# A Mamba block with a mixture of experts on one core: another order of loads, front, norms, scatters and gathers, and four C products inside the loop on VectorE

## What was changed

Ahead of the loop: all loads of weights go through SyncE's queue in one order, without the wait ahead of the load of the seven other batches; the first batch's norm is shared between ScalarE and VectorE; the fold of the convolution into the weights is done by halves; the table of functions is loaded after the norm; TensorE issues 24 idle matmuls first, instead of 28, and 7 more before the first spread; B of the first unit is loaded by halves; the shifts of the seven other batches are computed ahead of the loop. In the loop: the decays are made 2 steps ahead, not 3; the front's, norms', experts', gathers' and output's statements stand in another order within the step, and some at other steps; scatters come one step sooner and behind the C product; C products of steps 56, 217 and 226 join step 41 on VectorE.

```diff
-LEAD = 3
+LEAD = 2
 LATE = 2
-CLEAR = 8
-WARM = 28
+CLEAR = 4
+WARM, WARM_PAUSE = 24, 7
-C_ON_DVE = (41, LAST - 2, LAST - 1)
+C_ON_DVE = (41, 56, 217, 226, LAST - 2, LAST - 1)
...
-        return s0 + NSTEP + (11, 12, 12, 12, 10, 13, 13, 11)[k]
-    return s0 + (8, 8, 17, 22, 4, 22, 22, 17)[k]
+        return s0 + NSTEP + (12, 12, 12, 12, 10, 13, 13, 11)[k]
+    return s0 + (8, 8, 17, 21, 4, 23, 24, 17)[k]
...
         def sync_program(e):
             e.dma_start(cols[:, 0:NCOL], col_vectors).then_inc(in_front, 16)
+            e.dma_start(w_x[:, :, :, :], x_wT).then_inc(in_w, 16)
+            e.dma_start(w_dt[:, :, :], dt_wT).then_inc(in_w, 16)
+            e.dma_start(A_sb[:, :, :, :], A_log).then_inc(in_w, 16)
+            e.dma_start(x_rest, x[KB * P:, :].rearrange("(n p) h -> p n h", p=P)).then_inc(in_all_x, 16)
             e.dma_start(cst[:, P:], consts[:, P:]).then_inc(in_back, 16)
+            e.dma_start(outw_t, out_w).then_inc(in_out, 16)
...
             e.dma_start(flat_cwb[:, n:], conv_wT[n:].unsqueeze(0).broadcast_to([P, n])).then_inc(in_back, 16)
-            e.wait_ge(in_rest, 112)
-            e.dma_start(x_rest, x[KB * P:, :].rearrange("(n p) h -> p n h", p=P)).then_inc(in_all_x, 16)
...
-                for v in fronts(m, -6):
+                for v in fronts(m, -4, -4):
                     load_pair(v, 1)
...
         def tensor_program(e):
+            x_proj(0)
+            dt_proj(0, 0)
+            dt_proj(0, 1)
+            e.wait_ge(in_out, 64)
             for d in range(2):
...
-            x_proj(0)
-            dt_proj(0, 0)
-            dt_proj(0, 1)
+            for _ in range(WARM_PAUSE):
+                e.matmul(in_b[:, 0, 0:P], ones[:, :], ones[:, :], start=True, stop=True)
...
         # in the loop of TensorE, behind the gate and up matmuls of the experts' tiles now:
+                for v in fronts(m, -10, -10):
+                    dt_proj(v, 0)
+                for v in fronts(m, -9, -9):
+                    dt_proj(v, 1)
+                for b in gathers(m, 6):
+                    if b < NB - LATE:
+                        final_mm(b)
+                if m >= 9 and m - 9 < LAST - 4 and (m - 9) % 4 == 0:
+                    u2, s2 = divmod(m - 9, NSTEP)
+                    sum_states(u2, s2 // 4, 1)
...
+                for v in fronts(m, -8, -8):
+                    z_proj(v, 0)
+                for v in fronts(m, -7, -7):
+                    z_proj(v, 1)
...
         def vector_program(e):
+            shifts(1, NB - 1)
             for m in range(STEPS):
                 u, s = divmod(m, NSTEP)
-                if m == 2:
-                    shifts(1, NB - 1)
...
         def gpsimd_program(e):
+                for h in range(2):
+                    for v in fronts(m, (-8, -4)[h], (-8, -4)[h]):
+                        delta_du(v, h)
                 if m < LAST and m not in C_ON_DVE:
...
+                for c in range(NB):
+                    for k in range(KB):
+                        if R0 + 6 + (20 * c + 5 * k) // 8 == m:
```

More of the change, by code:

```diff
@@ L43, with front_step, fronts @@
 NCOL = 14
[L49 to L55, removed]
+def front_step(v, even, odd):
+    return NSTEP * v + (odd if v % 2 and v > 1 else even)
+def fronts(m, even, odd):
+    return [v for v in range(1, UNITS) if front_step(v, even, odd) == m]
 def turns(m, k):
@@ L63, in ln_step @@
 def ln_step(c, part):
-    return 3 * c + (-3, 0, 2, 2, 3, 4, 5)[part]
+    return (0, 3, 6, 9, 12, 15, 18, 21)[c] + (-3, 0, 2, 2, 3, 4, 5)[part]
 def norms(m, part):
@@ L238, in mamba_moe_kernel @@
         out_dbc = sem("out_dbc")
-        in_bc = sems("in_bc", 2)
+        in_half, in_bc = sems("in_half", 2), sems("in_bc", 2)
         in_pair = sems("in_pair", NP)
@@ L300, in wait_gated, with wait_bc @@
                 e.wait_ge(dve_gated, 1)
+        def wait_bc(e, v):
+            if v == 0:
+                for h in range(2):
+                    e.wait_ge(in_half[h], 16)
+            e.wait_ge(in_bc[v % 2], 32 * (v // 2 + 1) - (16 if v % 2 == 0 else 0))
         def du_slot(v, h):
@@ L351, in load_bc @@
                 if v == 1:
-                    e.wait_ge(dve_win, 4)
+                    e.wait_ge(dve_win, 6)
                 if v >= 2:
@@ L355, in load_bc @@
                     wait_c(e, NSTEP * (v - 1) - 1)
-                for dst, row in ((B_rep, DR), (C_rep, DR + DS)):
+                if v == 0:
+                    for h in range(2):
+                        e.dma_start(B_rep[:, 0, RH * h:RH * h + RH, :].rearrange("p r t -> p (r t)"),
+                                    dbc_d[0, DR:DR + DS, :].rearrange("(g r) t -> g (r t)", g=G)
+                                    [:, h * RH * L:(h + 1) * RH * L].unsqueeze(0).broadcast_to([DD, G, RH * L])
+                                    ).then_inc(in_half[h], 16)
+                for dst, row in ((B_rep, DR), (C_rep, DR + DS))[0 if v else 1:]:
                     e.dma_start(dst[:, k, :, :].rearrange("p r t -> p (r t)"),
@@ L397, in sync_program @@
                     load_again(b)
-                for v in fronts(m, -10):
+                for v in fronts(m, -10, -10):
                     store_dbc(v)
-                for v in fronts(m, -9):
+                for v in fronts(m, -9, -9):
                     load_bc(v)
-                for v in fronts(m, -7):
+                for v in fronts(m, -7, -7):
                     load_pair(v, 0)
-                for v in fronts(m, -6):
+                for v in fronts(m, -4, -4):
                     load_pair(v, 1)
-                for v in fronts(m, -2):
+                for v in fronts(m, -2, -2):
                     load_pair(v, 2)
@@ L424, in sync_program @@
                 for c in range(NB):
-                    if R0 + 6 + 20 * c // 8 == m:
+                    if R0 + 5 + 20 * c // 8 == m:
                         e.wait_ge(out_xn, 16 * (c + 1))
@@ L492, in turn_x @@
                 if b == 0:
+                    e.wait_ge(dve_xn2, 1)
                     e.wait_ge(in_front, 64)
@@ L505, in in_proj @@
                     pass
-                elif h and v:
+                elif h and not v:
+                    e.wait_ge(dve_win, 2)
+                elif h:
                     e.wait_ge(act_xin, 2 * v - 1)
@@ L510, in in_proj @@
                     if v == 0:
-                        e.wait_ge(dve_win, 2)
+                        e.wait_ge(dve_win, 1)
                 elif v:
                     if v == 1:
-                        e.wait_ge(dve_win, 4)
+                        e.wait_ge(dve_win, 6)
                     e.wait_ge(act_z, 2 * (v - 1) + 2)
@@ L525, in z_proj @@
                 if v == 0:
+                    e.wait_ge(dve_win, 3)
                     e.wait_ge(act_first, h + 1)
@@ L537, in x_proj @@
                 if v == 0:
-                    e.wait_ge(in_rest, 112)
+                    e.wait_ge(in_w, 48)
                 for h in range(2):
@@ L594, in bias_mm, with base_mm @@
                          start=True, stop=False, skip_group_check=True)
-            def residual_mm(b):
+            def base_mm(b, i):
                 e.wait_ge(in_base, 32 * (b + 1))
[L599 to L602, removed]
+                mm = e.matmul(F[:, :], ident, (x_in, xn_in)[i][:, :, :].rearrange("p k h -> p (k h)"),
+                              start=False, stop=False, skip_group_check=True)
+                if i:
+                    mm.then_inc(pe_base, 1)
             def experts_mm(b):
@@ L656, in tensor_program @@
                     spread_du(v, k // 2)
-                for v in fronts(m, -11):
+                for v in fronts(m, -11, -11):
                     x_proj(v)
@@ L682, in tensor_program @@
                         i.then_inc(pe_up, 1)
[L683 to L686, removed]
                 if m == 0:
@@ L689, in tensor_program @@
                     z_proj(0, 1)
-                for v in fronts(m, -16):
+                for v in fronts(m, -16, -16):
                     if v > 1:
                         in_proj(v, 0, 0)
-                for v in fronts(m, -15):
+                for v in fronts(m, -15, -15):
                     if v == 1:
@@ L696, in tensor_program @@
                     in_proj(v, 0, 1)
-                for v in fronts(m, -14):
+                for v in fronts(m, -14, -14):
                     in_proj(v, 1, 0)
-                for v in fronts(m, -13):
+                for v in fronts(m, -13, -13):
                     in_proj(v, 1, 1)
[L701 to L711, removed]
                 for n in tiles_at(m, 8):
@@ L726, in tensor_program @@
                         e.transpose(M[:, IFP:IFP + P], xs[:, (n + 1) % 2, :], ident).then_inc(pe_xs, 1)
+                for v in fronts(m, -10, -10):
+                    dt_proj(v, 0)
+                for v in fronts(m, -9, -9):
+                    dt_proj(v, 1)
[5 more added lines that the diff above has]
+                    sum_states(u2, s2 // 4, 1)
+                for b in range(NB):
```

(126 more changed lines are left out.)

22 lines of the change are left out of this document (8 added, 14 removed).

## The computation

```python
xn = layernorm(x)
def mamba(x, ...):                      # once forward, once over reversed positions
    xi, z = split(x @ in_w.T)           # 128 -> 2 x 256
    xi = silu(causal_conv(xi, 4 taps))
    dt, Bm, Cm = split(xi @ x_w.T)      # 8, 16, 16
    delta = softplus(dt @ dt_w.T + dt_b)
    # scan over 512 positions, state 256 x 16
    h = h * exp(delta * A) + (delta * xi) * Bm
    y = sum_n(h * Cm) + xi * D
    return (y * silu(z)) @ out_w.T
attn = concat(mamba(f), mamba(b)) @ combine_w.T + combine_b + xn
ffn  = down[e] @ (silu(gate[e] @ xn) * (up[e] @ xn))     # e = argmax of the router, 8 experts
out  = x + attn + ffn
```

## Where the time went without the edit

| what | before |
|---|---|
| time, median of three | 967.52 us |
| profiled execution: time, span | 972.05 us, 970.3 us |
| VectorE busy | 880.2 us (91%) |
| TensorE busy (matmul) | 833.9 us (86%) |
| GpSimd busy | 806.4 us (83%) |
| ScalarE busy | 700.7 us (72%) |
| mean granted TensorE clock | 0.909 |
| chain that ended last, by engine | PE 27%, issue 14%, ACT 9%, POOL 8%, DVE 2% |

### One profiled run, no edit

How to read it: one execution, slowest core, us unless ns; L and a number is a source line. 1 busy time by engine, 2 the same in 40 slices (tenths; PEclk the granted TensorE clock), 3 DMA queues, 4 the chain that set the end, 5 groups by cost and what they waited for, 6 DMA issues and landing times.

```text
span 970.3 us, 10705 instructions
## 1 busy us (share of the span) xinstructions
PE 833.9 (86%) x3003; PEld 335.4 (35%) x3003; DVE 880.2 (91%) x621; ACT 700.7 (72%) x1171; POOL 806.4 (83%) x454
## 2 busy tenths in 40 slices
PE   8788877886588988999898999989899899699577
PEld 5234322231133533444243444435343342124122
DVE  4899789998798899999799898998989899987987
ACT  4897864746458889887979789798887868374640
POOL 0479666999999989998698888988888899999993
PEclk9878889888798999999899998999999898888898
DMA  6667242343174537364463546555363434624300
GB/s 201 197 194 187 82 130 56 134 119 109 68 182 133 138 105 213 93 180 116 157 159 96 164 119 195 136 160 134 99 173 108 148 90 138 148 82 138 88 0 12
DMA packets 91309, 125.57 MB, mean 129 GB/s; under 512 B 8041, under 2 KB 62698, under 8 KB 87154
## 3 DMA queue, kind: packets, MB, share of 16 engines
q1 hardware_dynamic: 88464, 120.15, 44.2%
q0 software_dynamic: 2048, 4.20, 1.3%
q10 hardware_dynamic: 738, 0.53, 0.2%
HBM read 77.53 MB, written 14.29 MB: 95 GB/s over the span
## 4 chain that ended last, share of the span: by engine, by line
PE 27%; issue 14%; ACT 9%; POOL 8%; DVE 2%; ACTq 0%; POOLq 0%
PE y L580 9%; POOL hs L1300 5%; PE front L518 4%; PE in_b L556 3%; ACT L899 3%; ACT dA L890 2%; PE moe L721 2%; DVE hs L1087 2%; PE front L549 1%; PE front L626 1%; PE front L531 1%; PE moe L674 1%; POOL gu_w L1290 1%; PE moe L679 1%; PE front L592 1%
## 5 line engine op out<-in xcount | busy, mean ns | idle before, releaser
L1300 POOL TENSOR_TENSOR hs<-hs,C_rep 128x1024 f32<-128x1024 f32 x253 | 591.9, 2357 | 76.5 <-DVE hs L1087 42.1
L1068 DVE TENSOR_TENSOR in_b<-in_b,B_rep 128x1024 f32<-128x1024 f32 x256 | 300.6, 1219 | 57.0 <-PE in_b L556 53.6
L890 ACT ACTIVATE dA<-delta_rep,A_sb 128x511 f32<-128x511 f32 x512 | 333.7, 715 | 16.5 <-DVE hs L1087 8.9
L580 PE MATMUL y<-hs,cst 128*32 128x512 f32 x1024 | 280.0, 670 | 27.7 <-POOL hs L1300 15.9
L1087 DVE TENSOR_TENSOR_SCAN hs<-dA,in_b 128x1024 f32<-128x1024 f32 x128 | 285.3, 2269 | 6.3 <-PE y L580 6.3
L1085 DVE TENSOR_TENSOR_SCAN hs<-dA,in_b 128x1024 f32<-128x1024 f32 x128 | 285.2, 2268 | 4.2 <-PE y L580 4.2
L556 PE MATMUL in_b<-du,cst 128*128 128x512 f32 x256 | 146.4, 655 | 31.4 <-DVE hs L1087 22.9
L580 PEld LDWEIGHTS y<-hs,cst 128*32 128x32 f32 x1024 | 53.3, 117 | 207.8 <-issue 165.0
L518 PE MATMUL front<-xpad,w_in 128*128 128x512 f32 x248 | 121.2, 612 | 3.6 <-ACT xpad L809 1.9
L899 ACT ACT_TABLE_LOAD x71 | 91.1, 1283 | 17.9 <-PE moe L721 7.9
L556 PEld LDWEIGHTS in_b<-du,cst 128*128 128x128 f32 x256 | 45.1, 203 | 92.6 <-issue 91.5
(11 more groups left out here) (138 smaller groups left out, 811.7 us busy)
## 6 DMA issues: line engine op xcount, KB each, us to landing
delta_rep<-tmpA SPq DMA_DIRECT2D x126, 256.0 KB, 4.4
B_rep<-dbc_scratch SPq DMA_DIRECT2D x16, 1024.0 KB, 5.2
C_rep<-dbc_scratch SPq DMA_DIRECT2D x16, 1024.0 KB, 7.9
gu_w<-in_gate_up SPq DMA_DIRECT2D x39, 384.0 KB, 3.4
dn_w<-in_down SPq DMA_DIRECT2D x39, 192.0 KB, 2.6
xs<-sorted_tokens SPq DMA_DIRECT2D x39, 64.0 KB, 3.5
sorted_ffn<-ys SPq DMA_DIRECT2D x39, 64.0 KB, 2.1
sorted_tokens<-up_f SPq DMA_DIRECT2D x9, 256.0 KB, 4.7
```

What stands on the lines that cost most here:

```text
L580: i = e.matmul(Y[c * DD:(c + 1) * DD, :], sel, hs[:, (m + 2 * w + rh) % NH, r * L:(r + 1) * L], start=False, stop=(rh == 1 and r == RH - 1 ...
L890: i = e.activation(dA[:, m // 2 % NA, r * L + 1:(r + 1) * L], src, ACT.Exp, scale=A_sb[:, d, 2 * p + jj, r:r + 1])
L1068: e.tensor_tensor(to, in_b[:, 2 + 2 * odd, :].unsqueeze(1).broadcast_to([P, RH, L]), by, ALU.mult).then_inc(dve_mult, 1)
L1300: e.tensor_tensor(hs[:, m % NH, :], hs[:, m % NH, :], C_rep[:, u % 2, RH * rh:RH * rh + RH, :].rearrange("p r t -> p (r t)"), ALU.mult).th ...
```

## Expected

The prediction took VectorE to set the loop's time, with its products waiting for TensorE's spread of du. Start -3, C products +3.7 and -8, orders +1 gave about -6 us: 961 us, range 950 to 971 us.

## Timing with the edit

Run time stayed within half a per cent, down by 0.43%.

The changed kernel takes 965.42 us in the median of nine executions, the kernel before 971.49 us in nine. The ratio on record is 0.9957, 95% interval 0.9938 to 0.9977, so 0.43% or about 4.2 us faster. The two medians alone are 6.1 us apart: single executions spread by several us, and with the later runs counted the kernel before ranges from 964.4 to 973.8 us. Against the mean of its 63 executions on record, 969.0 us, the nine of the changed kernel average 965.3, 3.7 us less. The profiled one of the changed kernel took 965.03 us, with a span of 963.2 us. So the two profiles differ by 7.1 us, more than the kernels do, and what they show has to be checked against other traces.

A forecast was written before the change was run, and what follows sets the result against it.

The forecast's parts named there:

- VectorE's waits for the spread set the time, and TensorE's queue makes the spread late: Loop of steps: VectorE's products wait 53.6 us in all for du's spread, late behind whatever waits in TensorE's in-order queue.
- The start (shifts moved out of the loop, B loaded by halves) gives 3 us: Ahead of the loop: shifts fall into VectorE's 3.19 us wait, half-loaded B starts the first product sooner; -3 us.
- the prediction's terms for the two: Start and loop order: -3 us for the start, +1 us for the orders, the latter with a wide margin.
- The shifts (two small VectorE instructions for the norms of the other batches) cost 2.73 us on the path: Start of the loop: 2.73 us of shifts stand on the path between the first scans and the next product.
- Three C products cost 3 x 1.22 = 3.7 us: Loop, on VectorE: three more C products add 3.7 us there.
- They give back 8 us, half near 235 us and half near 820 to 850 us: Loop: GpSimd is relieved of 7.1 us; about 4 us returns near 235 us, as much near 820 to 850; -8 us.
- the prediction's C terms: Loop: three C products moved to VectorE cost +3.7 us there and give -8 us through GpSimd's relief.
- The orders (front, norms, experts, gathers) cost 1 us: Loop: other orders move work without removing any, TensorE stays about as full; +1 us with a wide margin.
- the forecast of 6 us: Whole kernel: the terms -3 + 3.7 - 8 + 1 sum to about -6 us, predicting 961 us.

## Looking back

### Why the gain was 4 us, and what the prediction had wrong

The measured gain is 0.43%, about 4.2 us. The largest part of it that the runs show comes from two C products (the multiplications of the states by C), those of steps 217 and 226, which moved from GpSimd to VectorE. With the three moved C products put back on GpSimd the changed kernel was at 0.9999 of before (0.9970 to 1.0027); with these two alone moved, and nothing else changed, the old kernel was at 0.9977 (0.9955 to 0.9999), and the stretch from step 216 to 254 took 136.4 us instead of 139.5. The four traces in which they are moved take 135.7 to 136.4 us there, the four others 139.3 to 139.5. GpSimd is full in this stretch (113 of 120 us busy), it also issues the gathers, and TensorE's queue waits for the gathered rows ahead of the next spread of du (the matmul that lays du out for VectorE's product with B); two products fewer let the gathers go out in time. In the old kernel with these two moved, VectorE pays 2.6 us for them and waits 5.2 us less. That the gathers are the link was read from the waits in two pairs of traces; no run moved a gather alone.

Point by point:

- *VectorE's waits for the spread set the time, and TensorE's queue makes the spread late.* The traces agree: the waits fell from 53.6 to 46.8 us in the profiled executions.
- *The start (shifts moved out of the loop, B loaded by halves) gives 3 us.* This is the step that failed. The lead is there, even 5 us at the second pair of scans (38.3 instead of 43.3 us), but the prediction added it to the end. By step 10 it is gone in every trace with the new start, whatever the loop: that pair of scans starts at 71.6 to 72.7 us, against 70.2 to 72.6 us with the old start. The front of the second unit and the first norms have a chain of their own, over ScalarE's queue, a store that lands at about 46 us, and TensorE's queue. With the store's wait removed, the wait at step 10 was longer and its product started at the same 69.6 us, though at a lower granted clock (0.50 instead of 0.69 from 59 to 66 us), so which link holds it stays open. With the start and the loop's order changed and the C products as before, nothing was gained (0.9999, as above), where the prediction's terms for the two come to 2 us less. The start alone measured 0.9978 (0.9959 to 0.9998), which is 0.2 to 4.0 us less and doesn't exclude 3 us; but from step 26 to 254 its trace took 822.5 us, against 822.6 before, so whatever it gained lies ahead of step 26, where single traces of the same instructions differ by over 5 us.
- *The shifts (two small VectorE instructions for the norms of the other batches) cost 2.73 us on the path.* Right as a stretch of that trace, wrong as work: ahead of the loop the same two instructions took 0.28 us. In the loop they had stood beside two products of GpSimd. Nor did they always cost it: in the run that changed only the three C products, the same shifts in the same place took 0.48 us.
- *Three C products cost 3 x 1.22 = 3.7 us.* They cost 5.7 in the changed kernel: 1.22 and 1.20 us for the late ones, 3.25 us for that of step 56, which met a product of GpSimd.
- *They give back 8 us, half near 235 us and half near 820 to 850 us.* Between the changed kernel without and with the three, VectorE's waits fell by 3.9 us from step 54 to 80 (13.1 to 9.2) and by 5.6 us from step 216 to 254 (13.0 to 7.4), 9.5 us in all. The early half depends on the order: in the old order steps 54 to 80 took 2.4 us longer with all three moved, in the new order 0.9 us less. Net of cost, the prediction's C terms come to -4.3 us. Measured, all three in the new order make the difference between 0.9999 and 0.9957, about 4 us. The prediction put the cost 2 us too small and the relief 1.5 us too small; that the net comes out right is luck.
- *The orders (front, norms, experts, gathers) cost 1 us.* The new order alone measured 0.9989 (0.9966 to 1.0011). Its trace shows 1.7 us less from step 200 to 216 and about 2 us less from 54 to 104; what it is worth in the time stays open.

So, by the ratio, the forecast of 6 us was too large by 2 us, and the start's 3 us, which its trace from step 26 on doesn't show, are more than that. The medians of the nine executions on each side are 6.1 us apart, as forecast, but this too would be luck, as the start's 3 us are part of the forecast. What stays open is the time before step 26: three kernels with the same instructions up to there reach it at 127.6, 133.0 and 133.3 us, and that spread hides effects of 2 us.

### What to carry to other kernels

A lead gained at the start of a software pipeline counts only if every later stage can use it: compare the start of the same iteration, a few stages on, in both traces, before adding it to the end. Move work off an engine in the stretch where it is full and where another queue waits for something it issues, here the gathers, and look at the neighbours of the moved instruction: the same product was cheap beside gathers and dear beside GpSimd's own product. When executions of one kernel spread more than the effect sought, the duration of one stretch, compared over all variants, tells the effect apart where the total time can't; but the stretches of two single traces don't add up to the difference of the times (8 us from step 26 to 254 here, against 4.2 us).

### What the runs showed of the hardware

A product on VectorE that reads both inputs from SBUF ran one after the other with a GpSimd product that does the same, not beside it. The changed kernel around step 56 (timeline):

```profile
248.03 2.37 POOL L1307 TENSOR_TENSOR hs<-hs,C_rep 128x1024 f32<-128x1024 f32 x1
248.24 3.25 DVE L1116 TENSOR_TENSOR hs<-hs,C_rep 128x1024 f32<-128x1024 f32 x1
...
250.56 1.81 POOL L1318 DMA_INDIRECT sorted_tokens<-attn_in,pos_u  x1 [0.17 <-issue]
```

VectorE began 0.21 us behind GpSimd and took 3.25 us; GpSimd's product ended at 250.40 us, and VectorE's 1.09 us after that, about the 1.22 us that it takes undisturbed. In the run with the three C products alone moved, the same product took 3.21 us. The shifts before, 2.73 us from 38.37 us on, stood beside two GpSimd products that ended at 41.06 us, and took 0.28 us elsewhere. The other way round, in the run with the two late C products alone moved, a GpSimd product of 128x512 elements that began 0.43 us behind VectorE's took 2.14 us instead of 1.27. The Trainium skill, "SBUF — State Buffer", section "Who interferes with whom", says that a VectorE instruction with two SBUF inputs contends with a GpSimd instruction that reads SBUF, and that the later one blocks until the first is done; the trace agrees, with 3.25 us instead of 1.22.

VectorE's product also delayed GpSimd's issue of an indirect transfer. The changed kernel at step 41:

```profile
189.39 1.01 POOL L1318 DMA_INDIRECT sorted_tokens<-attn_in,pos_u  x1 [0.17 <-issue]
190.31 1.22 DVE L1116 TENSOR_TENSOR hs<-hs,C_rep 128x1024 f32<-128x1024 f32 x1
190.70 1.66 POOL L1318 DMA_INDIRECT sorted_tokens<-attn_in,pos_u  x1 [0.30 <-issue]
```

The issue took 1.66 us instead of 1.01 and ended 0.83 us after VectorE's product; at step 56 it took 1.81 us and ended 0.88 us after it. The same section of the Trainium skill says that `tensor_tensor` was not seen to stall a DMA, and infers that descriptor generation is left alone by it; for the issue of an indirect transfer the measurement says otherwise, and it decides. Such an issue also reads the positions `pos_u` from SBUF, and whether that reading or the writing of descriptors waited isn't shown.
